# Decoder of two layers: setup, token weights and first self-attention merged into one program

## The edit

`setup` and `l0_token_weights` are gone; their work is done inside the blocks of `l0_attention`, with temporaries laid over tiles that the pipeline writes later. SyncE issues half of x, Wq, the norm weights, the tables, Wlk, Wlv and Wo in this order; ScalarE issues the identity, the other half of x, Wcmp, the value bias, the two bias rows (8 KB each, one partition), the small biases, the mask and the weights of the compressed entries. The query and key biases are spread over the partitions by eight matmuls of a row of ones (1 partition) with the bias row, each copied out of PSUM by ScalarE. ScalarE also makes the broadcast copy of the value bias into `kT`, which VectorE did. VectorE computes the logits with 16 multiply-and-sum instructions in place of one product and one reduction; the rest of the token weights, the split of the small biases and the copies of the mask are called within the first pass. The piece `token_weights` stands later in VectorE's order, in all passes.

```diff
-def setup(core, ahead):
...
-        @block.sync
-        def _(sp):
-            for name, n in BIASES:
-                at = BIAS_AT[name] // P
-                sp.dma_start(whole[at:at + n // P, :], A[name].rearrange("(a p) -> a p", p=P)).then_inc(bias_in, 16)
-            sp.dma_start(core.x[:, 0:half, :], A["x"][0:half, :, :].rearrange("b p h -> p b h")).then_inc(loaded, 16)
-            ahead.load_first(sp)
-            ahead.load_query_key(sp)
-            sp.wait_ge(loaded, 64)
-        @block.scalar
-        def _(act):
-            act.dma_start(core.x[:, half:B, :], A["x"][half:B, :, :].rearrange("b p h -> p b h")).then_inc(loaded, 16)
-            act.dma_start(core.ident[:, :], A["c_ident"]).then_inc(loaded, 16)
-            act.dma_start(causal_f[:, :], A["c_causal"]).then_inc(loaded, 16)
-            act.wait_ge(made, 6)
-            for j in range(3):
-                act.dma_start(core.bias_rows[j:j + 1, :].rearrange("o (a p) -> o a p", p=P),
-                              parts[:, j, :]).then_inc(spread, 16)
-            ahead.load_value_output(act)
-            act.wait_ge(spread, 48)
...
-        self.qkv_in, self.bias_in = [sem(f"a0_{n}_in") for n in "qkv"], [sem(f"a0_bias_{n}_in") for n in "qk"]
...
-    def load_query_key(self, eng):
...
-    def load_value_output(self, eng):
-        A = self.A
-        for dst, src, sem in zip(self.bias, ("L0_attn_bq", "L0_attn_blk"), self.bias_in):
-            eng.dma_start(dst[:, :], A[src].partition_broadcast(P)).then_inc(sem, 16)
-        eng.dma_start(self.qkv[2][:, :, :], A["L0_attn_Wlv"].rearrange("(t p) n -> p t n", p=P)).then_inc(self.qkv_in[2], 16)
-        for j, name in enumerate(("L0_attn_Wk", "L0_attn_Wv")):
-            eng.dma_start(self.c[:, :, j * D:(j + 1) * D], A[name].rearrange("(t p) n -> p t n", p=P)).then_inc(self.comp_in, 16)
-        eng.dma_start(self.o[:, :, :], A["L0_attn_Wo"].rearrange("(h p) n -> p h n", p=P)).then_inc(self.o_in, 16)
...
+        self.qkv_in = [sem(f"a0_{n}_in") for n in "qkv"]
...
+        bias_rows_n = BIAS_LEN // P
+        causal_f, whole, rest = qT[:, 0, :], qT[0:bias_rows_n, 1, :], qT[0:bias_rows_n, 2:4, :]
+        parts = prob[0][0:bias_rows_n, :, :].rearrange("p g t -> p (g t)")[:, 0:3 * P // 2].bitcast(BF16)
+        parts = parts.rearrange("p (j n) -> p j n", j=3)
+        one_row, bias_row = cT[0][0:1, 0, :], [rot[0], raw[1]]
+        logit, shifted, grown = half[:, 0:B], half[0:B, P:2 * P], half[0:B, 2 * P:3 * P]
+        stat = half[0:B, 3 * P:3 * P + 3 * NC].rearrange("p (j c) -> p j c", j=3)
...
+            part = B // 2
+            sp.dma_start(core.x[:, 0:part, :], A["x"][0:part, :, :].rearrange("b p h -> p b h")).then_inc(x_in, 16)
+            sp.dma_start(w_qkv[0][:, :, :], A["L0_attn_Wq"].rearrange("(t p) n -> p t n", p=P)).then_inc(weights.qkv_in[0], 16)
             for j, name in enumerate(("L0_attn_qn_w", "L0_attn_kn_w")):
-                sp.dma_start(wn[:, j, :], A[name].partition_broadcast(P)).then_inc(loaded, 16)
-            sp.dma_start(y[0:NH, 0:D], A["L0_attn_blv"].rearrange("(h d) -> h d", d=D)).then_inc(loaded, 16)
-            sp.wait_ge(loaded, 16 * LOADS)
+            for tab, name in ((cq, "c_cos"), (sq_tab, "c_sin"), (ck_tab, "c_cos"), (sk_tab, "c_sin"), (cc, "c_cos_c"), (sc_tab, "c_sin_c"),
+                              (cmask, "c_cmask"), (member, "c_member")):
+                sp.dma_start(tab[:, :], A[name]).then_inc(weights.tables_in, 16)
+            sp.dma_start(w_qkv[1][:, :, :], A["L0_attn_Wlk"].rearrange("(t p) n -> p t n", p=P)).then_inc(weights.qkv_in[1], 16)
+            sp.dma_start(w_qkv[2][:, :, :], A["L0_attn_Wlv"].rearrange("(t p) n -> p t n", p=P)).then_inc(weights.qkv_in[2], 16)
+            sp.dma_start(w_o[:, :, :], A["L0_attn_Wo"].rearrange("(h p) n -> p h n", p=P)).then_inc(weights.o_in, 16)
...
+            pool.memset(core.neghalf[:, :], -0.5).then_inc(half_ready, 1)
+            pool.memset(cv[:, :, :], 0.0).then_inc(cleared, 1)
+            pool.wait_ge(half_ready, 1)
+            pool.wait_ge(x_in, 32)
...
-            pe.wait_ge(loaded, 16 * LOADS)
-            pe.transpose(p_c[:, 0:NH], y[0:NH, 0:D], core.ident[0:NH, 0:NH]).then_inc(blv_turned, 1)
-            pe.wait_ge(tables, TABLES)
+            pe.wait_ge(ident_in, 16)
+            pe.wait_ge(blv_in, 16)
+            pe.transpose(p_blv, y[0:NH, 0:D], core.ident[0:NH, 0:NH]).then_inc(blv_turned, 1)
+            for j in range(2):
+                pe.wait_ge(row_in, 16 * 2)
+                pe.wait_ge(one_up, 1)
+                after(pe, row_up, NG * j)
+                for c, bank in enumerate(proj + work):
+                    pe.matmul(bank[:, :], one_row, bias_row[j][0:1, c * BANK:(c + 1) * BANK], start=True, stop=True).then_inc(row_made, 1)
+            pe.wait_ge(row_up, 2 * NG)
+            def turn_logits():
+                pe.wait_ge(logit_up, 2)
+                pe.transpose(p_logit, logit, core.ident[:, :]).then_inc(logit_turned, 1)
+            def turn_weights():
+                pe.wait_ge(weight_up, 3)
+                pe.transpose(p_weight, grown, core.ident[0:B, 0:B]).then_inc(weight_turned, 1)
...
+                    if isinstance(b, int) and b == 0 and (i, c) == (0, 2):
+                        turn_logits()
+                    if isinstance(b, int) and b == 0 and (i, c) == (1, 0):
+                        turn_weights()
...
+            act.dma_start(core.ident[:, :], A["c_ident"]).then_inc(ident_in, 16)
+            act.dma_start(core.x[:, part:B, :], A["x"][part:B, :, :].rearrange("b p h -> p b h")).then_inc(x_in, 16)
+            act.dma_start(weights.cmp[:, :], A["L0_attn_Wcmp"].rearrange("h o -> (h o)").partition_broadcast(P)).then_inc(weights.cmp_in, 16)
+            act.dma_start(weights.cmp_bias[:, :], A["L0_attn_bcmp"].partition_broadcast(P)).then_inc(weights.cmp_in, 16)
+            act.dma_start(y[0:NH, 0:D], A["L0_attn_blv"].rearrange("(h d) -> h d", d=D)).then_inc(blv_in, 16)
+            for j, name in enumerate(("L0_attn_bq", "L0_attn_blk")):
+                act.dma_start(bias_row[j][0:1, :], A[name].rearrange("(o n) -> o n", o=1)).then_inc(row_in, 16)
+            for name, n in BIASES:
+                at = BIAS_AT[name] // P
+                act.dma_start(whole[at:at + n // P, :], A[name].rearrange("(a p) -> a p", p=P)).then_inc(parts_in, 16)
+            act.dma_start(causal_f, A["c_causal"]).then_inc(causal_in, 16)
+            for j, name in enumerate(("L0_attn_Wk", "L0_attn_Wv")):
+                act.dma_start(w_c[:, :, j * D:(j + 1) * D], A[name].rearrange("(t p) n -> p t n", p=P)).then_inc(weights.comp_in, 16)
+            act.wait_ge(blv_turned, 1)
+            act.activation(kT[:, :, :], bcast(p_blv, [P, NH, D]), ACT.Copy, scale=0.5).then_inc(blv_up, 1)
+            for j in range(2):
+                for c, bank in enumerate(proj + work):
+                    act.wait_ge(row_made, NG * j + c + 1)
+                    act.copy(bias[j][:, c * BANK:(c + 1) * BANK], bank[:, :]).then_inc(row_up, 1)
...
+            def token_exp():
+                act.wait_ge(shifted_up, 2)
+                act.activation(grown, shifted, ACT.Exp).then_inc(grown_up, 1)
+            def spread_biases():
+                act.wait_ge(split, 6)
+                for j in range(3):
+                    act.dma_start(core.bias_rows[j:j + 1, :].rearrange("o (a p) -> o a p", p=P),
+                                  parts[:, j, :]).then_inc(spread, 16)
...
+                    if j == 0 and isinstance(b, int) and b == 0:
+                        token_exp()
+                        spread_biases()
...
-            dve.wait_ge(loaded, 16 * LOADS)
-            dve.wait_ge(weights.tables_in, 16 * len(weights.tables))
+            dve.memset(one_row, 1.0).then_inc(one_up, 1)
+            dve.memset(core.bias_rows[:, :], 0.0).then_inc(split, 1)
+            dve.memset(core.ones[:, :], 0.0).then_inc(ones_clear, 1)
+            dve.wait_ge(ones_clear, 1)
+            dve.memset(core.ones[0:3, :], 1.0).then_inc(ready, 1)
+            dve.wait_ge(weights.cmp_in, 32)
+            dve.wait_ge(x_in, 32)
+            slots = [t[:, k * H:(k + 1) * H] for t in (sq, raw[0]) for k in range(NH * D // H)]
+            for b in range(B):
+                product = dve.tensor_tensor_reduce(out=slots[b], in0=core.x[:, b, :], in1=weights.cmp[:, :], scale=1.0, scalar=0.0,
+                                                   op0=ALU.mult, op1=ALU.add, accum_out=logit[:, b:b + 1])
+            product.then_inc(logit_up, 1)
+            dve.wait_ge(logit_up, 1)
+            dve.tensor_scalar(logit, logit, weights.cmp_bias[:, 0:1], None, ALU.add).then_inc(logit_up, 1)
+            dve.wait_ge(norms_in, 32)
+            dve.wait_ge(weights.tables_in, 16 * 8)
             for j, (cos, sin) in enumerate(((cq, sq_tab), (ck_tab, sk_tab), (cc, sc_tab))):
                 w = wn[:, min(j, 1), :]
-                dve.tensor_tensor(cos[:, :], cos[:, :], w, ALU.mult).then_inc(tables, 1)
```

(131 more changed lines are left out.)

52 lines of the change are left out of this document (8 added, 44 removed), and 1 row of the table pieces.

## The program it belongs to

```python
q  = rope(rmsnorm(heads(x @ Wq + bq), qn_w))                   # 16 heads of 128
w_cmp = softmax((x @ Wcmp + bcmp).reshape(B, 32, 4))           # token weights, groups of 4 tokens
entries = einsum('bcr,bcrh->bch', w_cmp, x.reshape(B, 32, 4, 256))
ck, cv = entries @ Wk + bk, entries @ Wv + bv                  # compressed keys (then norm, rope) and values
ctx_sparse = attention of q over the top 8 of the 32 compressed entries
lk = rope(rmsnorm(heads(x @ Wlk + blk), kn_w)); lv = heads(x @ Wlv + blv)
ctx_local = causal attention of q over lk, lv
x = layernorm(x + (0.5 * (ctx_sparse + ctx_local)) @ Wo + bo)
# then: cross-attention, feed-forward, and a second layer of self-attention, cross-attention, experts
```

## Baseline

| | before |
|---|---|
| median of 3 runs | 2910.21 us (2908.11 to 2911.58) |
| profiled execution, span | 2906.6 us |
| TensorE matmul busy | 2533.4 us (87%) |
| VectorE busy | 1860.4 us (64%) |
| ScalarE busy | 1515.4 us (52%) |
| GpSimd busy | 443.3 us (15%) |
| DMA busy, first of 40 slices | 0.5, 188 GB/s |
| TensorE busy, first and second slice of 72.7 us | 0.3 and 0.9 |

### Profiler output for the unedited kernel

One profiled execution on the slowest core, in us unless ns is written; L12 is line 12 of the kernel. 1 busy time (PEld: TensorE's weight loads), 2 busy tenths in 40 slices (PEclk: granted clock), 3 DMA queues, 4 the chain that ended last, 5 costly groups with the idle time before them and its releaser, 6 DMA issues. The chain is left out here.

```text
span 2906.6 us, 47688 instructions
## 1 busy us (share of the span) xinstructions
PE 2533.4 (87%) x16768; PEld 1640.1 (56%) x16914; DVE 1860.4 (64%) x3871; ACT 1515.4 (52%) x2768; POOL 443.3 (15%) x687
## 2 busy tenths in 40 slices
PE   3999999999997567777777699799989989999998
PEld 1777777777774234444444355455556755655555
DVE  5677777777775789999999712366657732323222
ACT  1555555565563479999999611266656631111110
POOL 1112121121210212222222100011113300000000
PEclk9999999999999789999999799999999989999999
DMA  5000000000001299999999810400000011111110
GB/s 188 1 1 0 0 0 0 0 0 0 0 0 37 55 204 177 183 182 185 185 179 179 152 39 0 138 1 1 1 5 14 10 38 48 40 59 38 59 41 31
DMA packets 512491, 179.56 MB, mean 62 GB/s; under 512 B 471300, under 2 KB 499200, under 8 KB 511296
## 3 DMA queue, kind: packets, MB, share of 16 engines
q1 hardware_dynamic: 507752, 169.52, 29.4%
q10 hardware_dynamic: 4568, 7.74, 0.7%
HBM read 57.54 MB, written 2.23 MB: 21 GB/s over the span
## 5 line engine op out<-in xcount | busy, mean ns | idle before, releaser
L1640 DVE TENSOR_SCALAR_CACHE_REDUCE x_row<-x_p_s,x_nsq 128x1024 f32<-128x1024 f32 x512 | 622.1, 1278 | 28.9 <-PE x_p_s L1416 28.9
L1509 ACT ACTIVATE x_ints<-x_row,x_nb 128x2048 uint16<-128x2048 f32 x256 | 511.5, 1999 | 42.7 <-DMA x_turned<-x_ints 22.2
L1416 PE MATMUL x_p_s<-x_kT,x_qz 128*128 128x512 bf16 x929 | 296.9, 407 | 147.6 <-DVE x_row L1640 139.5
L2587 DVE TENSOR_TENSOR f_h<-f_act_g,f_p_u 128x512 f32<-128x512 f32 (+1 forms) x132 | 90.7, 687 | 506.7 <-PE f_p_y L2489 485.5
L2532 ACT ACTIVATE f_act_g<-f_p_g 128x512 f32<-128x512 f32 (+1 forms) x132 | 78.8, 597 | 550.8 <-PE f_p_g L2477 550.8
L2477 PE MATMUL f_p_g<-f_xT,f_wg 128*128 128x512 f32 x528 | 251.9, 600 | 1.2 <-ACT f_xT L2516 1.2
L2477 PE MATMUL f_p_u<-f_xT,f_wu 128*128 128x512 f32 x528 | 249.4, 595 | 0.0
L2489 PE MATMUL f_p_y<-f_wd,f_h 128*128 128x256 f32 (+1 forms) x1056 | 249.0, 379 | 0.0
L2489 PEld LDWEIGHTS f_p_y<-f_wd,f_h 128*128 128x128 f32 (+1 forms) x1056 | 200.5, 190 | 82.3 <-issue 61.4
L1416 PEld LDWEIGHTS x_p_s<-x_kT,x_qz 128*128 128x128 bf16 x1024 | 71.8, 101 | 271.0 <-DVE x_row L1640 244.9
L420 POOL TENSOR_TENSOR a_rstd<-a_ssq,neghalf 128x16 f32<-128x16 f32 x32 | 126.1, 3939 | 555.1 <-DVE a_ssq L813 555.1
(11 more groups left out here) (334 smaller groups left out, 4723.2 us busy)
## 6 DMA issues: line engine op xcount, KB each, us to landing
f_share<-f_kept SPq DMA_DIRECT2D x32, 256.0 KB, 3.1
x_turned<-x_ints SPq DMA_TRANSPOSE x224, 4.8
f_share<-f_kept SPq DMA_DIRECT2D x16, 224.0 KB, 2.9
f_share<-f_kept SPq DMA_DIRECT2D x16, 192.0 KB, 2.7
f_wg<-in_L_ffn_w_dram SPq DMA_DIRECT2D x2, 1408.0 KB, 7.9
f_wu<-in_L_ffn_w_dram SPq DMA_DIRECT2D x2, 1408.0 KB, 8.9
f_wd<-in_L_ffn_w_dram SPq DMA_DIRECT2D x1, 2816.0 KB, 13.2
f_share<-f_kept SPq DMA_DIRECT2D x16, 160.0 KB, 2.5
```

The costliest lines, as they stand in the source:

```text
L1416: mm = pe.matmul(p_s[n % SLOTS][:, c * BANK:(c + 1) * BANK], qz[b % 2][:, par, a, :], kT[:, a, at:at + BANK], start=True, stop=True)
L1509: act.activation(ints[k][:, :], rows[k][:, :, :].rearrange("p s n -> p (s n)"), ACT.Exp, bias=nb[:, k:k + 1], scale=-1.0, accum_out=esum[: ...
L1640: dve.tensor_scalar(rows[k][:, half, :], p_s[n % SLOTS][:, :], nsq[:, b % 2, h:h + 1], HIGHEST, ALU.mult, ALU.min, accum_out=(low if half ...
```

## Measured

The kernel needs nearly the same time, 0.16% less.

| | after |
|---|---|
| median of 18 runs | 2903.2 us (2895.49 to 2905.91) |
| kernel before, 18 runs beside them | 2907.86 us (2894.41 to 2911.58) |
| ratio to before | 0.9984, 95% interval 0.9976 to 0.9992 |
| profiled execution, span | 2903.5 us |
| TensorE matmul busy | 2549.2 us (88%) |

A forecast was written before the change was run, and what follows sets the result against it. The prediction took TensorE to bound the attention once its pipeline is full, so only the time before its first transposition of x could be won: 23 us less 3 given back is 20 us, giving 2890 us, between 2884 and 2897.

The forecast's parts named there:

- the sum for this start: Before TensorE's first transposition of x: 2.2 + 4.7 + 1 us from about 9.5, start at about 18 us, 23 us earlier.
- the time from which it counts: ScalarE, after issuing about 15 transfers, begins the copy for the value bias at about 9.5 us.
- what it adds: On ScalarE before x: value bias copy 2.2 us, eight bank copies 4.7, TensorE's first matmuls between them 1.
- The issuing: ScalarE at the kernel's start: about 15 transfers issued in some 7 us.
- the forecast 20 us: Whole kernel: 23 us won before TensorE starts on x, less 3 us given back in the first pass.
- the forecast 18 us: Start of the attention: TensorE starts on x at about 18 us, against 40.85 us before.
- VectorE's logits and tables: Before the first pass: logits from about 9 to 16 us, tables to about 18, beside the other work.
- The loss in the first pass: VectorE gets split, mask copies and token weights, about 4 us, and ScalarE three more issues; 3 us given back.
- the piece moved within every pass: Token weights later in VectorE's order: worth nothing in a stretch that TensorE fills.
- The strongest way to the other side: TensorE waits for the entries in all 16 passes, 1.5 us each, 24 us, about 2914 us; slower had chance 0.02.

## Looking back

### Why the prediction was wrong

**The main cause.** The forecast was 2890 us, 20 us faster; measured were 2903.2 us, 4.7 us faster. What the change wins is the time before TensorE first transposes a row of x, at 40.85 us in the kernel before. The step that failed is the sum for this start: ScalarE's copy of the value bias (2.2 us), eight bank copies (4.7 us) and 1 us for TensorE's matmuls between them, counted from about 9.5 us, so that TensorE starts on x at about 18 us, 23 us earlier. It started at 34.90 us, 5.95 us earlier than before. Two terms of that sum were too small by about the same amount: the time from which it counts (9.5 us against 19.0, since ScalarE's small loads landed late) and what it adds (7.9 us against 15.9, since TensorE spread the biases at its lower clock).

**The small loads.** The sum counted from 9.5 us, though its first term needs the value bias, and the prediction itself had Wq and the small loads in at about 14 us; counted from there TensorE would start on x at about 22 us, by this estimate. The value bias landed at 19.0 us. It was issued on ScalarE's queue behind ScalarE's half of x, and that half landed only at 16.7 us, since SyncE's queue took most of the transfer time: from 6.5 to 12.2 us both moved the same number of packets (321 and 323), but 1.79 MB of Wq in rows of 8 KB against 0.33 MB of x in rows of 1 KB. The Trainium skill, "DMA: Bandwidth & Descriptors", section on queues, rings and completion order, says that each transfer engine takes the queues in turn by packet; the equal numbers of packets agree. The issuing was slower too: forecast were some 7 us for about 15 transfers, and the 16 took 13.5 us, with 3.58 us for a single one of 0.5 KB, so that the value bias was issued only at 6.90 us. With both halves of x on SyncE's queue ahead of Wq, and nothing else changed, the value bias was issued at 3.05 us and landed at 11.2, TensorE's start moved from 34.9 to 27.1 us, and the kernel was 12.8 us faster than before. With Wq loaded in rows of 1 KB the bytes were shared evenly (1.09 and 1.02 MB) and x was in at 13.1 instead of 16.9 us. What the late issue costs apart from the place in the queue was not tried.

**The spreading.** The value bias's copy and the eight spreading steps stood in the sum at 7.9 us together, with ScalarE's copies of 0.59 us as the pace. They took 15.9 us: TensorE's matmuls were the pace, at 1.71 us a bank. At 2.4 GHz they would be 0.86, and the difference of 0.85 us over eight banks, 6.8 us by this estimate, is most of the 8.0 us that this term missed. TensorE ran at its lower level, 1.2 GHz, all through the spreading, and in the first query bank after it too. With the same matmuls over 128 rows, 127 of them zeros, the clock rose midway, a bank then took 0.86 us, TensorE's start moved to 30.8 us, and the kernel was 9.3 us faster than before. The Trainium skill, "TensorE: Matmul & The Clock Gate", Part 1, has the slow level as the default that activity releases. The projections of the kernel before agree, as their first bank took 3.4 us and the next 1.7; the spreading does not, as 15 us of one-row matmuls did not release it, and there the measurement decides.

**The spreading undone.** With the spreading replaced by broadcasting transfers of 1 MB each, as in the kernel before, the first projection started at 23.7 instead of 36.1 us, and the kernel was 19.2 us faster than before (14 to 24; 15.9 by the medians). That this is near the forecast 20 us is luck: its value bias landed at 21.2 us, 11.7 us later than the sum had it, and the 7.9 us of the copies were gone from the path. It does show that the spreading by TensorE took back some 12 us of what the rest of the change had won.

**Both together.** With x moved and the 128-row spreading TensorE started at 23.0 us, and the kernel was 15.1 us faster than before. What is left to the forecast 18 us is the first half of the spreading at the lower level and the value bias at 11 instead of 9.5 us. With x moved and the broadcasting transfers TensorE started on x at 13.0 us, 27.9 us earlier than before, but the kernel was only 16.0 us faster (10.2 to 22.1). In its trace the lead over the kernel before shrank from 27.9 us to 24.4 at the first projection, which waited for Wq, to 17.2 at the compressed keys and to 12.8 in the last pass, with waits for VectorE and a return of the lower clock on the way.

**What held, and what held by its size alone.** The biases set TensorE's start on x, as forecast; x itself was in at 16.9 us. VectorE's logits and tables lay beside it: they ended at 25.8 us, far ahead of the first projected bank at 39.3 us, though the logits started at 18.7 us and not at 9. The loss in the first pass was forecast as 3 us and measured as 3.2 us, but not where it was forecast: TensorE's wait for VectorE before the transposition of the compressed keys hardly changed (3.34 us, 3.27 before), and most of the loss is a new wait of 2.56 us before the key projection, for the token weights, which stand behind the split of the biases and the mask copies in VectorE's order. That the piece moved within every pass is worth nothing held: TensorE is busy for 99.5 of 100 us from 100 to 200 us. The strongest way to the other side, a wait for the entries in each pass, did not appear.

**What stays open.** From 4 to 5 us one queue moved no packet at all, in the changed kernel ScalarE's, in the kernel before SyncE's; in both the other queue's 1 MB of x had been issued first. By which mechanism, was not tried. Nor is it known why TensorE's lower level comes back in the first two passes: at 82 to 90 us in the kernel before (granted clock 0.57), at 78 to 86 us in the changed one, and in the kernels that start earlier in two or three stretches between 30 and 86 us. With x moved alone this left 4.5 of 7.9 us at the second pass. Later stages, which no edit touches, move single runs by some us more.

### What to carry to other kernels

A small load that starts a chain must not stand behind a large one on a queue, and its arrival can't be reckoned from total bytes and the average rate: two loaded queues shared the transfer engines by packets here (321 to 323), so the one with long rows got the bytes (1.79 MB to 0.33). Put what is needed first ahead of the big weights, and the small loads on a queue that holds nothing large. A matmul with one row that spreads a vector was not cheap at the start of this program: it ran at the lower clock and did not raise it, and two broadcasting transfers of 1 MB that nobody waits for were the better buy. And when a sum starts at a time, name the load that it waits for, and take the time at which that load lands.

### What the runs showed of the hardware

- Fifteen microseconds of nearly back-to-back matmuls with one row each (TensorE busy for 6.97 of the 7 us from 19 to 26) left TensorE at 1.2 GHz: 1056 ns a record, and the first query bank after them still 3.2 us. The same matmuls with 128 rows, mostly zeros, had it at 2.4 GHz midway: 592 ns. Each was seen in more than one kernel, with the spreading begun at 11 us as well as at 19. At the lower level both kinds take the same time, 1056 and 1061 ns.
- The granted clock in the profile reads 1.00 in that stretch of the changed kernel, from 19 to 26 us, as it does later at the full rate. Only the durations show the level there.
- Between two loaded queues the packets were equal within 4% from 6.5 to 12.2 us, with rows of 8 and of 1 KB (321 and 323 in the changed kernel) and with rows of 1 KB on both (1059 and 1100). Before that the queue whose half of x had been issued first, by 1.1 us, had the engines to itself: 345 packets to none from 4 to 5 us, and in the kernel before, where the other queue's half was first by 1.9 us, 372 to 2.
- An engine can be held up while it issues a load. One load of 0.5 KB took ScalarE 3.58 us to issue in the changed kernel, 1.00 us with Wq in rows of 1 KB on the other queue, and 0.74 us with ScalarE's half of x moved to SyncE.
- A product and sum over 256 columns by one instruction of VectorE starts every 0.35 us, so the 16 of them took 5.6 us (18.74 to 24.36 us) where one product and one reduction had taken 8.85.
